# A written-out order of steps in an eight-core decoder kernel: where the tile splits and Pool's sums stand

## The chip, the cores and the metric

One Trainium2 chip; the kernel runs on all 8 cores at once. Each core has two of the 16 batch elements, so 128 rows of 512 values, and all the weights; the cores do not talk to each other. The metric is the device time in microseconds of the slowest core, the median of the runs.

## The reference

Four layers, each cross-attention and then a feed-forward part, each on a layer norm of x and added back through the tanh of a gate:

```
x = x + tanh(g_xattn[l]) * xattn_l(layernorm(x), ctx)      # l = 0..3
x = x + tanh(g_ffn[l])   * ffn_l(layernorm(x))
```

- Layer 0 attention: 32 heads of 128, 4 key heads, keys over context and latents; feed-forward with activations quantized to 8-bit steps, gate and up of 256, silu.
- Layer 1 attention: 32 heads, 8 key heads, rotary positions on queries and keys, a mask; feed-forward: a dense product plus 8 LoRA experts mixed by a softmax router over the batch mean.
- Layer 2 attention: 16 heads of 96, 4 key heads; feed-forward: dense plus the two best of 8 LoRA experts per token.
- Layer 3: autocorrelation through Fourier matrices with the 8 best lags; feed-forward with gate and up of 1376, silu.

## The kernel before

Everything is done in fp32 accuracy on a TensorE that takes fp32r operands: each weight tile (128 x 2048 at most, 65 of them) arrives by DMA in one of 7 `raw` slots and is then split in halves of columns. `HI` (ScalarE, `split_hi`) copies a half to fp32r, `LO` (VectorE, `split_lo`) subtracts that from the raw half to get the remainder. Both go to one of 4 `split` slots. A product (`three`) then runs hi x hi, and the two mixed terms. The DMA of tile i waits until both LO of tile i-7 are done; the HI of tile i waits until the product that used tile i-4 is done.

Each core's engines run their own queue in the order in which `plan()` lists the steps. Nothing is reordered at run time: an instruction that waits for a semaphore holds up all behind it on its engine. The list comes from strings: `START`, then for each of three layers `HEAD`, `BODY` (once per group p, letters for the steps), `TAIL` and `FEED`, then `MIX` and `FEED3` for the last layer. The words `hi` and `lo` take the next half tile of the queue, so they set only where the splits stand, and a step that needs a tile pulls in what is missing. Some lists carry `WARM:bank:n`, n transposes of the identity whose result nobody reads.

An attention layer works in groups of four query heads (8, 8 and 4 groups). The letters and steps, with the engines that take part:

- `q` QUERIES: TensorE projects; ScalarE copies (layers 0 and 2).
- `r` QROPE (layer 1): VectorE multiplies the projection by the cosine and sine tables from PSUM (three instructions, into `rotary0` and `rotary1`); Pool sums the two into `qn` (`rotated`). `KROPE` is the same for the keys.
- `t` QTURN: TensorE transposes; VectorE (layers 0 and 2) or ScalarE (layer 1) copies to QT.
- `s` SCORES: TensorE; VectorE takes the minimum per row (`bias`, a reduce from PSUM); ScalarE does four exponentials with their sums.
- `n` SCALE: VectorE's reciprocal (`sinv`), Pool multiplies the probabilities (`prob`).
- `w` PTURN: TensorE transposes, ScalarE copies to `PT`.
- `v` PV: TensorE multiplies by V; ScalarE copies the result from PSUM to OT (high half), VectorE subtracts (low half, `OT`, reads PSUM).
- `o` WO: the output product of the group, 12 matmuls, the last four of which need OT's low half.

PSUM has 8 banks with names (`q0 q1 t s0 s1 p v o`); a step that writes one waits until the last reader of it is done.

The part of the builder that runs the list on an engine is

```python
            for step in steps:
                if step[0] in handlers:
                    handlers[step[0]](step)
```

Of the kernel before, what the change touches and what calls it, by code (L numbers as in the profile page):

```python
# [245 lines left out]
def tiles_of(step):  # L246
# [30 lines left out]
    if kind == "DOWN3":  # L277
# [1379 lines left out]
```

## Time and profile before

| | us |
|---|---|
| median of 3 runs | 338.24 (337.98 to 349.66) |
| profiled execution, its time | 337.75 |
| its span, slowest core (6) | 335.8 |
| spans of the 8 cores | 333.6 to 335.8 |
| TensorE busy in the span | 298.2 (89%) |
| VectorE busy | 261.7 (78%) |
| ScalarE busy | 202.6 (60%) |
| Pool busy | 44.4 (13%) |
| DMA queue, share of 16 engines | 60.5% |

The timeline gives a start, a duration, the engine, the operation with its source line, and in brackets the idle time before it and what ended that. Where rows of one kind follow each other they are merged with a count. The ends of matmuls are modelled, so two rows of TensorE can overlap by 0.16 us. Stages of core 6 by time: start to 13.7 us; layer 0 to 103.7; its feed-forward part (the gated stage) to 128.4; layer 1 to 203; router stage to 225; layer 2 to 268; its feed-forward part to 280; Fourier stage to 304; last stage to the end.

### The profile page before, as it was taken

The page shows a single profiled execution, that of the slowest core. Times are in us where ns is not written, and L with a number is a line of the kernel's source. Part 1 is how long each engine was busy: PE and PEld are TensorE (multiplying, and loading weights), DVE is VectorE, ACT ScalarE, POOL GpSimd, SP SyncE. Part 2 cuts the span into 40 slices and gives each one's busy share as a digit, 9 for nine tenths or more (in the row PEclk, how much of TensorE's full clock was granted, in tenths as well). Part 3 has the DMA queues.
Part 4 walks back from the last instruction along what each step waited for, and adds up shares of the span by engine and source line. Part 5 has one row for each costly group of instructions (what it writes and reads, how often), then busy time and mean ns, then how long its engine had stood idle before and what let it go on. Part 6 is the DMA issues. An engine that isn't in the chain of part 4 may idle for free.

```text
span 335.8 us, 4662 instructions; the slowest of 8 cores (333.6 to 335.8 us)
## 1 busy us (share of the span) xinstructions
PE 298.2 (89%) x1606; PEld 245.7 (73%) x1606; DVE 261.7 (78%) x448; ACT 202.6 (60%) x408; POOL 44.4 (13%) x38
## 2 busy tenths in 40 slices
PE   1499999999999768998999988989989988888995
PEld 0488888878788656877888767779887657846783
DVE  3578658977898899899999679567786477986892
ACT  1787678689966345675978573436787454301760
POOL 0000120011302121333533010000023110000000
PEclk9999999999999786999999999999999999999999
DMA  7999999987499424669976525337766630600000
GB/s 185 325 349 317 348 337 343 343 286 270 165 302 325 155 100 166 244 227 286 339 260 221 187 96 187 126 128 218 235 238 216 209 125 0 221 1 0 3 0 31
DMA packets 11111, 68.10 MB, mean 203 GB/s; under 512 B 1360, under 2 KB 1744, under 8 KB 4048
## 3 DMA queue, kind: packets, MB, share of 16 engines
q1 hardware_dynamic: 11088, 67.81, 60.5%
q8 instruction: 13, 0.21, 0.3%
q14 instruction: 10, 0.08, 0.1%
HBM read 67.54 MB, written 0.26 MB: 202 GB/s over the span
## 4 chain that ended last, share of the span: by engine, by line
PE 47%; DVE 27%; ACT 14%; issue 7%; DMA 3%; POOL 2%; SPq 0%; ACTq 0%; DVEq 0%; POOLq 0%
PE bank_q L592 16%; PE bank_o L592 11%; DVE split L1148 10%; ACT prob L1026 6%; PE bank_s L592 5%; ACT split L957 3%; DMA raw<-in_weights 3%; DVE bias L1270 2%; PE bank_v L741 2%; PE bank_s L720 2%; POOL prob L1509 1%; PE bank_p L729 1%; DVE rotary L1231 1%; ACT OT L957 1%; DVE OT L1286 1%
## 5 line engine op out<-in xcount | busy, mean ns | idle before, releaser
L1148 DVE TENSOR_TENSOR split<-raw,split 128x1024 fp32r<-128x1024 f32 (+3 forms) x130 | 151.7, 1200 | 12.4 <-ACT split L957 12.0
L957 ACT ACTIVATE split<-raw 128x1024 fp32r<-128x1024 f32 (+3 forms) x130 | 124.1, 1001 | 23.4 <-DMA raw<-in_weights 10.0
L592 PE MATMUL bank_q<-split,zT 128*128 128x512 f32 (+2 forms) x312 | 79.7, 406 | 4.0 <-ACT zT L957 2.0
L592 PEld LDWEIGHTS bank_q<-split,zT 128*128 128x128 f32 x312 | 58.9, 197 | 17.4 <-ACT zT L957 3.1
L592 PE MATMUL bank_o<-split,OT 128*128 128x512 f32 (+1 forms) x240 | 61.1, 403 | 1.7 <-DVE OT L1286 0.9
L592 PEld LDWEIGHTS bank_o<-split,OT 128*128 128x128 f32 (+1 forms) x240 | 43.9, 189 | 11.9 <-DVE OT L1286 1.3
L1509 POOL TENSOR_TENSOR prob<-prob,sinv 128x512 f32<-128x512 f32 (+1 forms) x20 | 19.2, 960 | 175.6 <-DVE sinv L1279 175.6
L1026 ACT ACTIVATE prob<-bank_s,bias 128x128 f32<-128x128 f32 (+1 forms) x80 | 26.7, 346 | 23.9 <-DVE bias L1270 23.8
L1493 POOL TENSOR_TENSOR qn<-rotary 128x512 f32<-128x512 f32 x9 | 18.6, 2067 | 27.3 <-DVE rotary L1233 25.9
L741 PE MATMUL bank_v<-PT,V 128*128 128x256 f32 (+1 forms) x80 | 20.7, 381 | 1.0 <-ACT PT L957 0.7
L1286 DVE TENSOR_TENSOR OT<-bank_v,OT 128x512 fp32r<-128x512 f32 (+1 forms) x20 | 13.8, 688 | 9.5 <-ACT OT L957 9.5
L720 PE MATMUL bank_s<-KT,QT 128*128 128x128 f32 (+2 forms) x160 | 20.7, 272 | 0.0
L609 PEld LDWEIGHTS bank_v<-ident_sb 128*128 128x128 f32 x162 | 18.9, 192 | 1.2 <-issue 1.0
L720 PEld LDWEIGHTS bank_s<-KT,QT 128*128 128x128 f32 (+1 forms) x160 | 19.7, 192 | 0.2
L609 PE MATMUL bank_v<-ident_sb 128*128 128x128 f32 x162 | 19.1, 275 | 0.0
L1026 ACT ACTIVATION_READ_ACCUMULATOR prob<-bank_s,bias 128x1 f32 x80 | 16.3, 204 | 0.0
L741 PEld LDWEIGHTS bank_v<-PT,V 128*128 128x128 f32 (+1 forms) x80 | 13.6, 185 | 3.3 <-ACT PT L957 1.6
L957 ACT ACTIVATE PT<-bank_p 128x512 f32<-128x512 f32 x20 | 12.1, 607 | 4.7 <-PE bank_p L729 4.7
L957 ACT ACTIVATE zT<-bank_t 128x256 fp32r<-128x256 f32 x12 | 3.9, 380 | 18.2 <-PE bank_t L621 18.2
L729 PE MATMUL bank_p<-ident_sb,prob 128*128 128x128 f32 x80 | 12.4, 277 | 2.7 <-POOL prob L1509 2.7
L729 PEld LDWEIGHTS bank_p<-ident_sb,prob 128*128 128x128 f32 x80 | 9.4, 141 | 7.0 <-POOL prob L1509 5.6
L957 ACT ACTIVATE OT<-bank_v 128x512 fp32r<-128x512 f32 (+1 forms) x20 | 12.1, 603 | 3.2 <-PE bank_v L741 3.2
(195 smaller groups left out, 351.3 us busy)
## 6 DMA issues: line engine op xcount, KB each, us to landing
raw<-in_weights SPq DMA_DIRECT2D x54, 1024.0 KB, 8.2
raw<-in_weights SPq DMA_DIRECT2D x7, 768.0 KB, 5.3
inv<-in_ffn SPq DMA_DIRECT2D x1, 1152.0 KB, 23.1
four<-in_fourier SPq DMA_DIRECT2D x1, 896.0 KB, 10.5
rope_sb<-in_rope SPq DMA_DIRECT2D x1, 512.0 KB, 20.6
raw<-in_weights SPq DMA_DIRECT2D x1, 512.0 KB, 4.3
raw<-in_weights SPq DMA_DIRECT2D x1, 384.0 KB, 3.2
route_sb<-in_route SPq DMA_DIRECT2D x1, 324.0 KB, 9.6
```

The lines of the kernel that those rows point to most:

```text
L592: mm = pe.matmul(out, lhs[i][a], rhs[i][b], start=first and i == a == b == 0, stop=last and i == len(lhs) - 1 and (a, b) == passes[2][:2])
L609: pe.matmul(bank[name][:, 0:P], ident[:, :], ident[:, :], start=True, stop=True)
L720: mm = pe.matmul(bank[o][:, t * n:(t + 1) * n], QT[g % 2][0:hd, t * P:(t + 1) * P], KT[0:hd, k0:k0 + n], start=lay != 1, stop=lay != 1 or ...
L729: mm = pe.transpose(bank["p"][:, t * P:(t + 1) * P], prob[g % 2][:, t * P:(t + 1) * P], ident[:, :])
L741: mm = pe.matmul(bank["v"][0:hd, b * n:(b + 1) * n], V[:, v0:v0 + hd], PT[:, b * n:(b + 1) * n], start=True, stop=True)
L957: act.activation(dst, src, ACT.Copy, **scaled).then_inc(act_done, one(step, event))
L1026: ins = act.activation(dst, bank["s%d" % (g % 2)][:, t * n:(t + 1) * n], ACT.Exp, bias=bias[:, c:c + 1], scale=-1.0, accum_out=ssum[:, c:c ...
L1148: dve.tensor_tensor(w[:, 1, half(i, h)], raw[i % RAW_SLOTS][:, half(i, h)], f(w[:, 0, half(i, h)]), ALU.subtract).then_inc(dve_done, one(s ...
L1270: dve.tensor_reduce(bias[:, c:c + G], bank["s%d" % (g % 2)][:, 0:G * n].rearrange("p (t k) -> p t k", t=G), AX_X, ALU.min).then_inc(dve_do ...
L1286: dve.tensor_tensor(lo, bank["v"][0:hd, :].rearrange("p (b g q) -> p b g q", b=BC, g=G), f(hi), ALU.subtract).then_inc(dve_done, one(step, ...
L1493: pool.tensor_tensor(dst[:, :], turned[0][:, :], turned[1][:, :], ALU.add).then_inc(pool_done, one(step, "out"))
L1509: pool.tensor_tensor(pr, pr, inv, ALU.mult).then_inc(pool_done, one(step, "p"))
```

## The change

The strings are written anew. Every step keeps its instructions; the order of TensorE's steps is the same, but for the counts of the warm-up steps; the tiles come in the same order. What changes is where HI and LO stand among the other steps of ScalarE and VectorE, and with them a few steps relative to each other. `START`, `HEAD`, `BODY`, `TAIL`, `FEED0` to `FEED3` and `MIX` are all rewritten so, which makes two lines fewer: all later line numbers are smaller by two. Of the table the start, the groups' strings and the gated stage's, where the counts of the warm-up steps go from 9 and 12 to 11 and 15:

```diff
-START = """hi LN:a0 TURN:a0 hi lo lo SPREAD:a0 TURN:ctx GATES hi SPREAD:ctx hi hi lo"""
+START = """LN:a0 TURN:a0 hi GATES hi lo SPREAD:a0 lo TURN:ctx hi SPREAD:ctx hi lo hi"""
...
-BODY = ("""hi lo q lo w s o t n v hi x hi lo lo hi""",
-        """q w hi s lo n r o lo lo hi hi t v hi lo""",
-        """lo lo q w hi s lo o n t v hi""")
+BODY = ("""lo hi q lo w s o t n v hi hi hi hi x lo lo""",
+        """hi lo q w s lo n o r t hi lo v lo hi hi""",
+        """lo q w hi s lo n o t v hi""")
...
-FEED0 = """lo lo OUT:0 LN:f0 hi VALUES:1:1 lo hi hi KEYS:1:1 hi hi WARM:p:9:0 hi QUANT0 lo hi QTURN0:0 KROPE:0 lo
-    QTURN0:1 lo GATE0 QUANT0I hi hi WARM:p:12:1 KROPE:1 KTURN:0 QTURN0:2 lo DOWN0 KTURN:1 LN:a1 TURN:a1 hi hi lo
-    lo"""
+FEED0 = """lo OUT:0 LN:f0 VALUES:1:1 hi KEYS:1:1 hi hi hi lo WARM:p:11:0 QUANT0 lo QTURN0:0 lo QTURN0:1 KROPE:0 lo
+    GATE0 QUANT0I WARM:p:15:1 hi hi KTURN:0 QTURN0:2 hi hi KROPE:1 lo hi DOWN0 KTURN:1 hi LN:a1 TURN:a1 lo hi"""
...
```

The first place is VectorE in layer 1, from the reciprocal of group 1 on: the rotary products of group 3 (`rotary0`, `rotary1`), which Pool then sums, and what follows them. Before:

```order
L1279 RECIPROCAL sinv<-ssum 128x4
L1231 TENSOR_TENSOR rotary0<-bank_q1,cossin_q 128x512
L1232 TENSOR_TENSOR rotary1<-bank_q1,cossin_q 128x4x64
L1233 TENSOR_TENSOR rotary1<-bank_q1,cossin_q 128x4x64
L1148 TENSOR_TENSOR split2<-raw2,split2 128x1024 x2
L1286 TENSOR_TENSOR OT0<-bank_v,OT0 128x2x4x64
L1148 TENSOR_TENSOR split3<-raw3,split3 128x1024
L1270 TENSOR_REDUCE bias<-bank_s0 128x4
```

and now:

```order
L1277 RECIPROCAL sinv<-ssum 128x4
L1229 TENSOR_TENSOR rotary0<-bank_q1,cossin_q 128x512
L1230 TENSOR_TENSOR rotary1<-bank_q1,cossin_q 128x4x64
L1231 TENSOR_TENSOR rotary1<-bank_q1,cossin_q 128x4x64
L1146 TENSOR_TENSOR split2<-raw2,split2 128x1024
L1284 TENSOR_TENSOR OT0<-bank_v,OT0 128x2x4x64
L1146 TENSOR_TENSOR split2<-raw2,split2 128x1024
L1146 TENSOR_TENSOR split3<-raw3,split3 128x1024
L1268 TENSOR_REDUCE bias<-bank_s0 128x4
```

OT's low half (L1286, now L1284) went between the two halves of the tile in `split2`, and a half of the tile in `split3` came ahead of the minimum; the groups after this one have the same pattern, one split, OT, two splits.

The second place is ScalarE at the end of layer 1, from the exponentials of group 5 (`prob1`) on, with the copies of QT for groups 6 and 7. Before:

```order
L1026 ACTIVATE prob1,ssum<-bank_s1,bias 128x64 x4
L957 ACTIVATE split2<-raw3 128x1024
L957 ACTIVATE split3<-raw4 128x1024
L957 ACTIVATE QT0<-bank_t 128x512
L957 ACTIVATE OT0<-bank_v 128x2x4x64
L957 ACTIVATE split3<-raw4 128x1024
L957 ACTIVATE PT<-bank_p 128x512
L1026 ACTIVATE prob0,ssum<-bank_s0,bias 128x64 x4
L957 ACTIVATE QT1<-bank_t 128x512
L957 ACTIVATE split0<-raw5 128x1024
L957 ACTIVATE OT1<-bank_v 128x2x4x64
L1026 ACTIVATE prob1,ssum<-bank_s1,bias 128x64 x4
```

and now:

```order
L1024 ACTIVATE prob1,ssum<-bank_s1,bias 128x64 x4
L955 ACTIVATE QT0<-bank_t 128x512
L955 ACTIVATE split2<-raw3 128x1024
L955 ACTIVATE OT0<-bank_v 128x2x4x64
L955 ACTIVATE split2<-raw3 128x1024
L955 ACTIVATE split3<-raw4 128x1024
L955 ACTIVATE PT<-bank_p 128x512
L1024 ACTIVATE prob0,ssum<-bank_s0,bias 128x64 x4
L955 ACTIVATE QT1<-bank_t 128x512
L955 ACTIVATE split3<-raw4 128x1024
L955 ACTIVATE OT1<-bank_v 128x2x4x64
L955 ACTIVATE split0<-raw5 128x1024
L1024 ACTIVATE prob1,ssum<-bank_s1,bias 128x64 x4
```

The copy of QT stands right behind the exponentials, OT's high half behind one split, and the splits come after them.

The third place is ScalarE at the start: the first tile (`split0`), the turned latents (`zT`) and the gates. Before:

```order
L957 ACTIVATE split0<-raw0 128x1024
L957 ACTIVATE zT<-bank_t 128x256 x2
L957 ACTIVATE split0<-raw0 128x1024
L980 ACTIVATE hid<-zT 128x16x64
L957 ACTIVATE ctxT<-bank_t 128x256 x2
L986 ACTIVATE tanh_gates<-gates_sb 128x8
```

and now:

```order
L955 ACTIVATE zT<-bank_t 128x256 x2
L955 ACTIVATE split0<-raw0 128x1024
L984 ACTIVATE tanh_gates<-gates_sb 128x8
L955 ACTIVATE split0<-raw0 128x1024
L978 ACTIVATE hid<-zT 128x16x64
L955 ACTIVATE ctxT<-bank_t 128x256 x2
```

The copies of `zT` went ahead of the first split and the gates' tanh between the two halves.

## Rows read from the trace of the kernel before

**Rows 1.** Cores: span and mean granted clock.

```profile
core 2: 334.0 us, clock 0.990
...
core 6: 335.8 us, clock 0.985
```

**Rows 2.** Windows of core 6: gated stage, one group of layer 1. Columns: us, busy (instructions).

```profile
103.70:128.40 24.70, 18.43 (x105) 15.37 (x103) 22.77 (x51) 11.04 (x17) 7.32 (x5) 0.85 0.55 189
...
163.90:172.16 8.26, 8.26 (x47) 6.98 (x46) 8.03 (x11) 6.66 (x16) 2.76 (x2) 1.00 0.83 301
```

**Rows 3.** Timeline, layer 1, two groups. Columns: start, us, engine, [idle before <-releaser].

```profile
160.26 0.69 DVE L1286 TENSOR_TENSOR OT<-bank_v,OT 128x512 fp32r<-128x512 f32 x1 [0.28 <-ACT OT L957]
...
160.87 1.33 DVE L1148 TENSOR_TENSOR split<-raw,split 128x1024 fp32r<-128x1024 f32 x1
...
165.28 1.21 DVE L1148 TENSOR_TENSOR split<-raw,split 128x1024 fp32r<-128x1024 f32 x1
...
165.50 2.14 POOL L1493 TENSOR_TENSOR qn<-rotary 128x512 f32<-128x512 f32 x1 [0.73 <-PE bank_v L741]
...
166.41 2.32 DVE L1148 TENSOR_TENSOR split<-raw,split 128x1024 fp32r<-128x1024 f32 x1
```

**Rows 4.** Timeline, layer 1, group of the first output product.

```profile
150.51 3.45 DVE L1148 TENSOR_TENSOR split<-raw,split 128x1024 fp32r<-128x1024 f32 x2
...
151.63 2.11 PE L592 MATMUL bank_o<-split,OT 128*128 128x512 f32 x8
...
154.62 0.50 PE L592 MATMUL bank_o<-split,OT 128*128 128x512 f32 x1 [0.88 <-DVE OT L1286]
```

**Rows 5.** Timeline, end of layer 1, by engine.

```profile
189.18 0.38 PE L713 MATMUL bank_s<-far,one_r 128*128 128x256 f32 x1 [0.63 <-ACT QT L957]
...
194.79 0.66 PE L729 MATMUL bank_p<-ident_sb,prob 128*128 128x128 f32 x4 [0.17 <-POOL prob L1509]
...
196.13 1.13 PE L741 MATMUL bank_v<-PT,V 128*128 128x256 f32 x4 [0.69 <-ACT PT L957]
...
186.90 0.41 DVE L1270 TENSOR_REDUCE bias<-bank_s 128x4 f32<-128x256 f32 x1
...
187.34 0.31 ACT L1026 ACTIVATE prob<-bank_s,bias 128x64 f32<-128x64 f32 x1 [2.64 <-DVE bias L1270]
...
188.93 0.61 POOL L1509 TENSOR_TENSOR prob<-prob,sinv 128x256 f32<-128x256 f32 x1 [4.77 <-DVE sinv L1279]
...
193.23 1.50 POOL L1509 TENSOR_TENSOR prob<-prob,sinv 128x256 f32<-128x256 f32 x1 [3.69 <-DVE sinv L1279]
```

**Rows 6.** Timeline, start.

```profile
12.60 1.09 PE L621 MATMUL bank_t<-ident_sb,ctx_sb 128*128 128x128 f32 x4 [4.56 <-DVE zT L1195]
...
16.96 2.94 ACT L957 ACTIVATE split<-raw 128x1024 fp32r<-128x1024 f32 x3
...
18.50 5.75 PE L592 MATMUL bank_s<-split,hid 128*128 128x512 f32 x24
```

**Rows 7.** Timeline, gated stage: core 6, then core 2.

```profile
113.86 3.65 PE L771 MATMUL bank_v<-split,qT 128*128 128x256 f32 x16 [1.12 <-ACT qT L1052]
...
117.55 0.88 DVE L1331 SCALAR_TENSOR_TENSOR gu<-bank_v,sc,inv 128x256 f32<-128x256 f32 x2 [0.89 <-PE bank_v L771]
...
112.91 2.14 PE L771 MATMUL bank_v<-split,qT 128*128 128x256 f32 x16 [1.11 <-ACT qT L1052]
...
115.66 0.86 DVE L1331 SCALAR_TENSOR_TENSOR gu<-bank_v,sc,inv 128x256 f32<-128x256 f32 x2
```

**Rows 8.** Windows of core 6: its two stretches at half clock.

```profile
113.94:117.36 3.42, 3.42 (x17) 3.42 (x18) 2.72 (x2) 0.00 (x0) 1.59 (x1) 0.50 0.20 48
...
124.18:131.01 6.83, 4.75 (x14) 3.50 (x15) 6.44 (x17) 3.15 (x5) 2.25 (x3) 0.50 0.52 196
```

**Rows 9.** Timeline, router stage and last stage.

```profile
215.35 0.60 ACT L957 ACTIVATE hT<-bank_v 128x512 fp32r<-128x512 f32 x1 [1.94 <-PE bank_v L845]
...
330.17 1.16 PE L592 MATMUL bank_o<-split,hT 128*128 128x512 f32 x4 [0.46 <-ACT hT L957]
```

More of the change, by code:

```diff
@@ L279, in tiles_of @@
     return []
-START = """hi LN:a0 TURN:a0 hi lo lo SPREAD:a0 TURN:ctx GATES hi SPREAD:ctx hi hi lo"""
-HEAD = ("""hi QUERIES:0:0 lo hi lo VALUES:0:0 lo hi VALUES:0:1 hi lo hi hi lo hi lo KEYS:0:0 lo lo lo KEYS:0:1
+START = """LN:a0 TURN:a0 hi GATES hi lo SPREAD:a0 lo TURN:ctx hi SPREAD:ctx hi lo hi"""
+HEAD = ("""lo hi QUERIES:0:0 VALUES:0:0 hi hi lo lo hi VALUES:0:1 lo hi lo KEYS:0:0 hi hi lo lo lo lo KEYS:0:1
     QTURN:0:0 hi""",
-        """BLANK lo QUERIES:1:0 hi QUERIES:1:1 hi QROPE:0 lo QROPE:1 QTURN:1:0 hi lo""",
-        """lo SPREAD:a2 hi lo lo QUERIES:2:0 VALUES:2:0 VALUES:2:1 hi lo hi lo hi lo hi KEYS:2:0 KEYS:2:1 lo QTURN:2:0
-    hi hi""")
@@ L310 @@
-MIX = """hi LN:a3 lo hi FORWARD3 lo WARM:v:4:6 hi hi INVERSE3 WARM:v:28:7 lo LAGS3 WTURN3 lo lo MIX3 lo lo RESULT3
-    WARM:v:7:8"""
-FEED3 = """LN:f3 TURN:f3 GATE3:0 hi hi lo GATE3:1 hi hi lo lo GATE3:2 lo HTURN3:0 hi hi lo GATE3:3 hi hi lo lo HTURN3:1
-    lo GATE3:4 HTURN3:2 hi GATE3:5 HTURN3:3 hi DOWN3:0 lo lo HTURN3:4 DOWN3:1 HTURN3:5 ADD3 DOWN3:2"""
+        """BLANK QUERIES:1:0 lo lo hi hi QROPE:0 lo QROPE:1 QUERIES:1:1 hi QTURN:1:0""",
+        """lo SPREAD:a2 QUERIES:2:0 VALUES:2:0 VALUES:2:1 hi hi hi lo lo lo hi lo KEYS:2:0 KEYS:2:1 hi hi QTURN:2:0 lo""")
@@ new lines @@
+BODY = ("""lo hi q lo w s o t n v hi hi hi hi x lo lo""",
+        """hi lo q w s lo n o r t hi lo v lo hi hi""",
+        """lo q w hi s lo n o t v hi""")
+TAIL = ("""lo QUERIES:0:7 hi ROPE PTURN:0:5 SCORES:0:6 WO:0:4 lo hi hi SCALE:0:6 QTURN:0:7 lo PV:0:5 PTURN:0:6 hi
+    SCORES:0:7 SCALE:0:7 WO:0:5 lo hi lo lo lo hi PV:0:6 lo KEYS:1:0 hi lo PTURN:0:7 hi WO:0:6 lo PV:0:7 hi hi
+    lo lo VALUES:1:0 WO:0:7 hi""",
+        """PTURN:1:5 SCORES:1:6 QTURN:1:7 WO:1:4 lo lo SCALE:1:6 hi PV:1:5 hi SCORES:1:7 PTURN:1:6 lo hi WO:1:5
+    SCALE:1:7 PV:1:6 lo lo PTURN:1:7 hi PV:1:7 lo WO:1:6 hi WO:1:7 lo hi hi""",
+        """lo QUERIES:2:3 hi SCORES:2:2 PTURN:2:1 QTURN:2:3 WO:2:0 lo hi SCALE:2:2 lo hi PV:2:1 PTURN:2:2 hi SCORES:2:3
+    lo lo SCALE:2:3 PV:2:2 WO:2:1 hi lo hi PTURN:2:3 lo WO:2:2 PV:2:3 hi lo WO:2:3 hi hi lo hi""")
@@ new lines @@
+BESIDE = """- - MASK HOT - -"""
+FEED0 = """lo OUT:0 LN:f0 VALUES:1:1 hi KEYS:1:1 hi hi hi lo WARM:p:11:0 QUANT0 lo QTURN0:0 lo QTURN0:1 KROPE:0 lo
+    GATE0 QUANT0I WARM:p:15:1 hi hi KTURN:0 QTURN0:2 hi hi KROPE:1 lo hi DOWN0 KTURN:1 hi LN:a1 TURN:a1 lo hi"""
+FEED1 = """OUT:1 LN:f1 lo WARM:v:11:3 TURN:f1 lo MEAN1 LORA1 hi lo ROUTE1 SCORE1 COEF1 hi hi lo BASE1 hi HTURN1 BASE1LO
+    lo lo hi UP1 hi ADD1 WARM:v:14:4 hi LN:a2 hi lo TURN:a2 lo lo"""
+FEED2 = """OUT:2 CONTEXT3 BIAS2 LN:f2 TURN:f2 lo ROUTE2 BASE2 lo HTURN2 BASE2LO ADD2 WARM:v:15:5"""
@@ L316, in step_of @@
+MIX = """hi hi LN:a3 lo hi hi FORWARD3 hi WARM:v:7:6 hi INVERSE3 lo lo LAGS3 WARM:v:28:7 lo lo lo WTURN3 MIX3 RESULT3
+    WARM:v:5:8"""
+FEED3 = """LN:f3 TURN:f3 GATE3:0 hi lo GATE3:1 hi lo GATE3:2 HTURN3:0 hi hi hi hi lo lo lo lo GATE3:3 HTURN3:1 hi
+    GATE3:4 hi lo lo hi hi HTURN3:2 GATE3:5 lo HTURN3:3 lo DOWN3:0 HTURN3:4 DOWN3:1 HTURN3:5 ADD3 DOWN3:2"""
 def step_of(word):
```

10 lines of the change are left out of this document (removed).

## Prediction

> **What bounds the kernel now.** I read the cores first: they lie within 2.2 us of each other, and those that show one stretch less at half clock are the short ones [rows 1]. Then the busy times by stage: in a steady group of layer 1 TensorE is busy for all of the 8.26 us and VectorE for 8.03 of them, while the gated stage behind layer 0 leaves TensorE idle for 6 of 24.7 us [rows 2]. So a reordering is worth only what TensorE waits, and the bound has to be read place by place, in the timeline of each engine. The waits that are left are of two kinds. In the feed-forward stages they belong to serial chains whose steps no order shortens. In layer 1 they are VectorE being late. There the reader is to see two things. VectorE's split costs 1.21 us alone, but the second split behind the rotary products takes 2.32 us, and Pool's sum beside them takes 2.14 us [rows 3]. And TensorE's first output product (`WO:1:0`) stops after 8 of its 12 matmuls for the low half of OT, which stands behind these two splits, 3.45 us together [rows 4]. At the end of the layer nothing of the query projections is left to fill TensorE, and VectorE's minimum comes at 186.90 though the scores were there at about 184; ScalarE waits 2.64 us for it, and the delay comes back on TensorE three times [rows 5].
>
> **The change, part by part.** Same instructions, other places. Only the counts of the warm-up steps differ: five more in the gated stage, one fewer in the rest together. The tiles keep their order, and so does SP's queue. Layer 0's groups keep theirs on every engine.
>
> *Start.* ScalarE now copies the turned latents before the first tile's half instead of behind it, and TensorE turned the context only at 12.60, directly ahead of the first query matmuls [rows 6]. Now that is done before the tile arrives, and the queries can start when ScalarE has copied the tile's second half, 12.6 instead of 13.3: 0.7 us. The next product needs the second tile's first-half and second-half copies. The latter is the first of the three that start at 16.96, so it ends at about 18.0 as before, and TensorE came to that product at 18.50 [rows 6]: 0.5 us survive. The gates' small step moves ahead of the second half; its data comes at about the same time as the tile, so it costs 0.1 at most. I take −0.5 (0 to −0.7; 0 where the clock rises early and the tile is waited for anyway).
>
> *Gated stage.* The split of the down tile goes ahead of the key rotation, so that Pool's sum meets one split instead of two. VectorE comes 0.6 to 1.1 us sooner to the gate's output. On core 6 this is worth nothing, since TensorE needs 3.65 us for the gate product at half clock and VectorE waits 0.89 us for it, until 117.55; on core 2 it takes 2.14 us and VectorE is the late one, at 115.66 [rows 7]. Against it, ScalarE's last half of the gate tile now stands behind the value copy, which waits for TensorE; from their places in the timeline VectorE will idle some 0.5 us before that split, but Pool's product of the quantizer then runs in the hole, which it would otherwise have taken from the next operation: +0.1. I take −0.3 (0 to −1.6, the last if the first slow stretch goes too).
>
> *Layer 1, fourth group.* Behind the rotary products there is now one split, then OT's low half from PSUM, then the other split. The nearest row is the one group where it stood so already: OT's half took 0.69 beside Pool's sum and the split behind it 1.33 instead of 2.32 [rows 3]. So OT's half comes at about 151.7 to 152.4, before TensorE wants it at 153.5. The hole of 0.88 us between the modelled end and the next matmul (1.04 from start to start) closes [rows 4]: −1.0.
>
> The Trainium skill ("SBUF — State Buffer", section "SBUF: two separate sides") says that VectorE with two SBUF inputs and GpSimd take a shared pair of ports in turn, whoever starts first for its whole instruction. By that rule the split behind OT's half would still wait for the last 0.5 us of Pool's sum, where the nearest row shows 0.12; VectorE would win 0.5 us per group instead of 1.0. Both leave TensorE's 1.0 us here as it is.
>
> *Layer 1, the five groups after it.* TensorE is full there [rows 2], so VectorE's gain only lets it be early: 0. What covers it: the order on ScalarE also changes. The copy of QT now follows the exponentials at once and waits there for TensorE's transposes, about 1.5 us; behind it queue a half tile (1.0 us, as three in a row take 2.94 [rows 6]), OT's high half and three more. OT's high half then comes some 0.6 us later than now, and VectorE waits about 1.1 us for it, nearly all that it wins from Pool. It reaches the minimum when TensorE's scores are ready, with 0.1 us to spare, and the exponentials end 3.7 us before TensorE wants the probabilities. So the cover holds; if it did not, see the second rival.
>
> *End of layer 1.* I followed the new order with today's durations. QT for group 6 is copied 0.9 sooner, so its scores start 0.4 sooner; the split between them and the minimum is no longer stretched: the minimum comes at 185.2 instead of 186.90, and the exponentials at 185.8 instead of 187.34. Scores of group 7 then start at 187.7 instead of 189.18 (−1.5). The last reciprocal now has OT's half behind it and no split, so Pool's scaling takes about 0.6, as it did on this shape at 188.93, instead of 1.50. The transposes behind it come at 192.9 instead of 194.79, and the last product with V at 194.2 instead of 196.13 [rows 5]: −1.9 in all (−0.9 if only the idle times in the rows go, 0.63 + 0.17 + 0.69, less what comes back; −2.5 if nothing does).
>
> *The rest.* Behind layer 1 ScalarE does three half tiles of 768 columns between the router's exponentials and the copy of hT that TensorE waits for; they end at about 215.6, the copy started at 215.35 [rows 9]: +0.2 (0 to +0.5). Around it, in layer 2, the Fourier stage and the last stage, splits move to where the engines idled. I followed the last stage: gate block 3 comes 1.4 us later on VectorE, block 4 sooner, and the halves that TensorE waits for are ready 0.2 to 0.4 us ahead. The last wait, for ScalarE's copy of the last chunk [rows 9], stays: 0. The warm-up transposes fall into idle time: 0.
>
> Sum: −0.5 − 0.3 − 1.0 − 1.9 + 0.2 = −3.5 us. The profiled execution took 337.75 us, 1.95 over its span; the median of the three runs is 338.24. I take the sum off the median: **334.7 us**, own range 332.8 to 336.6.
>
> **Rivals.**
> *The slow clock goes.* In both stretches at half rate, 3.42 and 6.83 us, TensorE was busy for 3.42 and 4.75 us [rows 8]. The new order warms it with 11 and 15 steps instead of 9 and 12 just there. Without the first stretch the gate product takes 1.5 us less [rows 7] and VectorE, early now, can use all of it: 1.6 more than I took. Without the second, half of 4.75, less the waits for other engines between, is 1.5. That gives 331.6. For it: core 2 has no first stretch with the old order, with the same gaps. Against: the gaps between the quantizer's steps stay as long as they were, and the slow stretch has to go on all eight cores. The Trainium skill ("TensorE: Matmul & The Clock Gate", section "What's actually happening") says that the gate follows how busy the array has been, and looks at times of its own, not the kernel's; by it more warm-up helps some cores and not others, while the slowest core sets the time.
> *The gain is eaten by ScalarE.* Its wait for the transposes makes OT's high half late. With only 0.1 us to spare, 0.4 us more per group over five groups makes VectorE late for the end, which then keeps about 0 to 1 of its 1.9 us, and the fourth group's hole opens again in the next: 337.5.
> *Slower.* In the last stage four half tiles now stand on ScalarE before gate block 3 and three before the copy of chunk pair 2. If a copy of them is late by its own length (1.0), TensorE stops before `DOWN3:1` for the low halves, where I count 0.2 to 0.4 us of margin; with the same at the hT copy and the two transposed copies at the end of layer 2 and in the gated stage, four places by 1.0 to 1.6 each, about 6 us less the 3.5: 341. It decides from 0.4 us of lateness on.
>
> **How the numbers follow.** Forecast 0.57, slow clock gone 0.13, eaten 0.20, slower 0.10. The range takes in both first rivals with their bounds: 331.2 to 338.6. A change of 2% is 6.8 us, about what a measurement of this kernel can tell from no change; 331.5 would be the mark. Faster by more than that: 0.11 (most of the first rival, a little of the forecast). Slower: 0.03. Within: 0.86.
>
> **What would show it.** In the profile after: ctx transposes before 12 us; the split and Pool's sum in layer 1 at 2.14 still for Pool (it still meets the first split), but no split of 2.3; `WO:1:0` without its hole; steady groups of 8.26 us with VectorE idle about 1 us before OT; Pool's last scaling of layer 1 at 0.6; layer 1 shorter by 2.9 between its first queries and its last output product; then stages of the same length. Wrong if the groups are longer than 8.3, if a stage behind layer 1 grows by more than 0.5, or if the spans follow the clock's stretches more than the order.

## The result and the profile after

| | us |
|---|---|
| kernel before, median (337.7 to 349.66, 5 runs) | 337.98 |
| changed kernel, median (334.44 to 365.29, 5 runs) | 335.78 |
| ratio, 95% interval | 0.9928 (0.9904 to 0.9953) |
| profiled execution after, its time | 336.26 |
| its span, slowest core (6) | 334.3 |
| predicted (range) | 334.7 (331.2 to 338.6) |

The change wins 2.4 us, less than 2%; the prediction was 3.5. Left out of every ratio, of the times given for the experiments and of their mean spans are the runs in which cores of a die had a lower granted clock for most of the time (365.29 is one), and where none or too few others are left, beside the kernel before or of the experiment itself, no ratio is given.

**The cores**, to be read against [rows 1]: one core is 3 us longer than the others.

```profile
core 2: 331.5 us, clock 0.994
...
core 6: 334.3 us, clock 0.984
```

**The windows** of core 6, as [rows 2]: the gated stage, and one round of VectorE in layer 1, from one reciprocal to the next.

```profile
104.68:129.18 24.50, 19.38 (x115) 16.52 (x113) 21.05 (x51) 12.82 (x19) 6.91 (x5) 0.86 0.63 222
...
164.53:172.19 7.66, 7.66 (x41) 6.44 (x40) 7.43 (x11) 6.64 (x15) 2.75 (x2) 1.00 0.90 323
```

The window of 8.26 us in [rows 2] was such a round of VectorE too, in the kernel before from one of these rows to the other:

```profile
163.90 0.18 DVE L1279 RECIPROCAL sinv<-ssum 128x4 f32<-128x4 f32 x1 [0.23 <-ACT prob L1026]
...
172.16 0.18 DVE L1279 RECIPROCAL sinv<-ssum 128x4 f32<-128x4 f32 x1 [0.23 <-ACT prob L1026]
```

It is not the length of a group. TensorE's group is 8.35 us long in both kernels, from one output product to the next (161.11 and 169.46 before), and now:

```profile
161.00 3.05 PE L590 MATMUL bank_o<-split,OT 128*128 128x512 f32 x12
...
169.35 3.05 PE L590 MATMUL bank_o<-split,OT 128*128 128x512 f32 x12
```

So VectorE's round was 0.09 us shorter than TensorE's group before, and is 0.69 shorter now. Where the prediction and the expectations below say groups of 8.26, the measured length is 8.35. There are three such full groups behind the first output product, where the prediction counts five.

**The start**, timeline of core 6, against [rows 6]. The gates' tanh waits 1.55 us for its load, and the second half of the first tile stands behind it:

```profile
9.87 1.06 ACT L955 ACTIVATE split<-raw 128x1024 fp32r<-128x1024 f32 x1 [1.21 <-DMA raw<-in_weights]
...
12.48 0.21 ACT L984 ACTIVATE tanh_gates<-gates_sb 128x8 f32<-128x8 f32 x1 [1.55 <-DMA gates_sb<-in_gates]
...
13.79 5.46 PE L590 MATMUL bank_q<-split,zT 128*128 128x512 f32 x12 [2.07 <-ACT split L955]
```

**A steady group**, timeline of core 6, VectorE and then Pool, against [rows 3]. The split of 2.32 is gone; the one behind OT takes 1.72, and VectorE's whole round falls from 8.26 to 7.66:

```profile
159.37 1.23 DVE L1146 TENSOR_TENSOR split<-raw,split 128x1024 fp32r<-128x1024 f32 x1
...
160.52 0.68 DVE L1284 TENSOR_TENSOR OT<-bank_v,OT 128x512 fp32r<-128x512 f32 x1
...
161.12 1.72 DVE L1146 TENSOR_TENSOR split<-raw,split 128x1024 fp32r<-128x1024 f32 x1
...
159.54 2.21 POOL L1491 TENSOR_TENSOR qn<-rotary 128x512 f32<-128x512 f32 x1 [0.74 <-DVE rotary L1231]
```

**The first output product**, against [rows 4]. The twelve matmuls are one row now, without the hole:

```profile
152.63 3.06 PE L590 MATMUL bank_o<-split,OT 128*128 128x512 f32 x12
...
152.79 0.68 DVE L1284 TENSOR_TENSOR OT<-bank_v,OT 128x512 fp32r<-128x512 f32 x1
```

**The end of layer 1**, against [rows 5], by engine. The minimum comes at 185.03, Pool's last scaling takes 0.61, and TensorE's last product with V waits 1.07 us:

```profile
187.61 0.47 PE L711 MATMUL bank_s<-far,one_r 128*128 128x256 f32 x1
...
192.87 0.60 PE L727 MATMUL bank_p<-ident_sb,prob 128*128 128x128 f32 x4
...
194.53 1.10 PE L739 MATMUL bank_v<-PT,V 128*128 128x256 f32 x4 [1.07 <-DVE OT L1284]
...
185.03 0.42 DVE L1268 TENSOR_REDUCE bias<-bank_s 128x4 f32<-128x256 f32 x1
...
193.69 0.69 DVE L1284 TENSOR_TENSOR OT<-bank_v,OT 128x512 fp32r<-128x512 f32 x1 [2.37 <-ACT OT L955]
...
185.52 0.32 ACT L1024 ACTIVATE prob<-bank_s,bias 128x64 f32<-128x64 f32 x1
...
193.06 0.60 ACT L955 ACTIVATE OT<-bank_v 128x512 fp32r<-128x512 f32 x1 [0.52 <-PE bank_v L739]
...
193.56 0.59 ACT L955 ACTIVATE PT<-bank_p 128x512 f32<-128x512 f32 x1
...
191.41 0.61 POOL L1507 TENSOR_TENSOR prob<-prob,sinv 128x256 f32<-128x256 f32 x1 [2.92 <-DVE sinv L1277]
```

**The gate product** of core 6, against [rows 7]. The granted clock still falls to half here, 0.58 us behind the product's start; the window is that stretch.

```profile
115.56:118.97 3.41, 3.41 (x19) 3.41 (x18) 1.80 (x4) 0.14 (x1) 2.13 (x1) 0.50 0.75 293
...
114.98 3.29 PE L769 MATMUL bank_v<-split,qT 128*128 128x256 f32 x16 [1.12 <-ACT qT L1050]
...
118.32 0.88 DVE L1329 SCALAR_TENSOR_TENSOR gu<-bank_v,sc,inv 128x256 f32<-128x256 f32 x2 [1.61 <-PE bank_v L769]
```

**Router and last stage**, against [rows 9]:

```profile
213.90 0.58 ACT L955 ACTIVATE hT<-bank_v 128x512 fp32r<-128x512 f32 x1
...
328.67 2.33 PE L590 MATMUL bank_o<-split,hT 128*128 128x512 f32 x9 [0.45 <-ACT hT L955]
```

The clearest view was one that I worked out from the timelines: the time from the start of one TensorE step to the start of a later one, the median of the 8 cores. The cores agree within 0.03 us on most of them, so a tenth of a microsecond can be placed, though a whole run is known to 0.8 only.

| us from ... to ... | before | after |
|---|---|---|
| WO:1:0 to the query transposes behind it | 4.03 | 2.90 |
| from there to PTURN:1:5 (three groups of 8.35 and the way into the end) | 26.37 | 26.37 |
| PTURN:1:5 to WO:1:6 | 14.88 | 13.40 |
| WO:1:6 to the first queries of layer 2 | 27.19 | 27.36 |
| from there to the last product (DOWN3:2) | 106.07 | 106.00 |

These sum to −2.51. What comes ahead of them differs by core and is the subject of half of the experiments: from the gated stage's first warm-up transposes (WARM:0, directly ahead of the quantized tile's) to WO:1:0, 42.3 to 43.4 before and 41.8 to 43.4 after, with the half-clock stretches.

### The profile page after: what moved, and what is told of

It is laid out like the page before. It is cut to its first block, busy times and chain, and to the rows that moved or that the text cites. A ratio compares the mean times of both kernels' runs of the same rounds, so it can differ in the third digit from the quotient of the medians.

```text
span 334.3 us, 4678 instructions; the slowest of 8 cores (331.1 to 334.3 us)
## 1 busy us (share of the span) xinstructions
PE 299.1 (89%) x1614; PEld 247.3 (74%) x1614; DVE 257.9 (77%) x448; ACT 201.8 (60%) x408; POOL 43.2 (13%) x38
## 4 chain that ended last, share of the span: by engine, by line
PE 57%; DVE 21%; ACT 11%; issue 5%; DMA 3%; POOL 2%; SPq 0%; ACTq 0%; DVEq 0%; POOLq 0%
PE bank_q L590 18%; PE bank_o L590 16%; DVE split L1146 6%; PE bank_s L590 5%; ACT prob L1024 4%; PE bank_v L739 3%; DMA gates_sb<-in_gates 3%; PE bank_s L718 3%; ACT split L955 3%; DVE bias L1268 2%; PE bank_p L727 2%; ACT OT L955 1%; POOL qn L1491 1%; DVE x_sb L1140 1%; POOL prob L1507 1%
## 5 line engine op out<-in xcount | busy, mean ns | idle before, releaser
L1146 DVE TENSOR_TENSOR split<-raw,split 128x1024 fp32r<-128x1024 f32 (+3 forms) x130 | 149.3, 1182 | 18.7 <-ACT split L955 18.3
L590 PEld LDWEIGHTS bank_q<-split,zT 128*128 128x128 f32 x312 | 59.1, 197 | 19.9 <-ACT zT L955 3.1
L1507 POOL TENSOR_TENSOR prob<-prob,sinv 128x512 f32<-128x512 f32 (+1 forms) x20 | 18.3, 914 | 173.8 <-DVE sinv L1277 173.8
L1284 DVE TENSOR_TENSOR OT<-bank_v,OT 128x512 fp32r<-128x512 f32 (+1 forms) x20 | 13.7, 686 | 7.8 <-ACT OT L955 7.8
L607 PE MATMUL bank_v<-ident_sb 128*128 128x128 f32 x160 | 18.8, 275 | 0.0
L1268 DVE TENSOR_REDUCE bias<-bank_s 128x4 f32<-128x512 f32 (+1 forms) x20 | 11.5, 576 | 2.8 <-PE bank_s L718 2.7
```

The lines of the kernel that those rows point to most:

```text
L590: mm = pe.matmul(out, lhs[i][a], rhs[i][b], start=first and i == a == b == 0, stop=last and i == len(lhs) - 1 and (a, b) == passes[2][:2])
L607: pe.matmul(bank[name][:, 0:P], ident[:, :], ident[:, :], start=True, stop=True)
L1146: dve.tensor_tensor(w[:, 1, half(i, h)], raw[i % RAW_SLOTS][:, half(i, h)], f(w[:, 0, half(i, h)]), ALU.subtract).then_inc(dve_done, one(s ...
L1268: dve.tensor_reduce(bias[:, c:c + G], bank["s%d" % (g % 2)][:, 0:G * n].rearrange("p (t k) -> p t k", t=G), AX_X, ALU.min).then_inc(dve_do ...
L1284: dve.tensor_tensor(lo, bank["v"][0:hd, :].rearrange("p (b g q) -> p b g q", b=BC, g=G), f(hi), ALU.subtract).then_inc(dve_done, one(step, ...
L1507: pool.tensor_tensor(pr, pr, inv, ALU.mult).then_inc(pool_done, one(step, "p"))
```

## Experiments

The kernel before ran beside each set, on three chips; its median was 337.72, 360.52 and 338.00. "Mean span" is over all cores of the runs that count: 334.8 for the kernel before (21 runs; mean of the slowest cores 335.9), 331.9 for the changed one (4 runs; slowest 333.6).

**Layer 1 alone.** The kernel before with `HEAD[1]`, `BODY[1]` and `TAIL[1]` of the changed one (one word moved from one to the other end for the counts):

```diff
-        """q w hi s lo n r o lo lo hi hi t v hi lo""",
+        """hi lo q w s lo n o r t hi lo v lo hi hi""",
```

> The kernel before with layer 1's strings alone from the changed kernel (group, first and last part); start, layer 0, the gated stage and all behind layer 1 as before. Theory one, the gain is the order inside layer 1: the hole of the first output product goes (1.1 us), the end of the layer is 1.5 us shorter, five groups between stay at 8.26 us, in all 2.6 us between the first queries of layer 1 and its last output product, so the kernel takes 335.3 us (334.9 to 335.8), no more than the changed one. Theory two, the gain came with the gated stage or with the clock: then less than half of it shows here, 336.8 or more, and the steps inside layer 1 keep their distances where the clock is the same.

335.17 us (3 runs), ratio 0.9919 (0.9903 to 0.9935). The distances are 2.90, 26.37, 13.40, and all others as before. Theory one holds: layer 1 alone brings the gain, within the interval all of it. Mean span 332.1, which is 2.7 less than before, where the distances add up to 2.6.

**Start alone**, on the kernel before:

```diff
-START = """hi LN:a0 TURN:a0 hi lo lo SPREAD:a0 TURN:ctx GATES hi SPREAD:ctx hi hi lo"""
+START = """LN:a0 TURN:a0 hi GATES hi lo SPREAD:a0 lo TURN:ctx hi SPREAD:ctx hi lo hi"""
```

> The kernel before with the start's string alone from the changed kernel. Theory one, the gates' load holds ScalarE: the first query product starts at 12.9 to 13.8 us and the product with V 0.3 to 1.0 us later than in the kernel before; 338.3 to 339.0 us. Theory two, that of the prediction (the gates cost 0.1, the early copies win): 0.5 shorter, 337.5. Theory three, it is the rise of the clock alone: 338.0 and the product with V at 17.1 to 18.5 as before.

337.72 us, ratio 0.9999 (0.9985 to 1.0013). The queries started at 11.8 to 12.7, earlier than theory one said, the product with V at 16.8 to 17.9, which lies within what cores with the old start show (16.3 to 18.8 in two profiles). The interval reaches from −0.5 to +0.4 us, so the time alone just fails to exclude the prediction's 0.5; the mean span is 334.7, 0.1 less than before, and the margins below say the same. Refuted is my first reading of the trace after, that the gates' wait costs 0.3 to 1.0 on every core.

**Gates back**, on the changed kernel:

```diff
-START = """LN:a0 TURN:a0 hi GATES hi lo SPREAD:a0 lo TURN:ctx hi SPREAD:ctx hi lo hi"""
+START = """LN:a0 TURN:a0 hi hi lo SPREAD:a0 lo TURN:ctx GATES hi SPREAD:ctx hi lo hi"""
```

> The changed kernel with one step of the start put back: the gates' tanh on ScalarE stands behind the copy of the turned context again, not between the two halves of the first tile. Theory one, the gates' load holds ScalarE: the second half of the first tile then follows the first at once (starts at about 10.9 us instead of 11.6 to 12.6), the first query product starts at 12.0 to 12.3 instead of 12.9 to 13.8, and the product with V behind it at 16.9 to 17.6 instead of 17.9 to 19.0; the whole kernel is 0.7 to 1.8 us shorter than the changed one, 334.0 to 335.1. Theory two, the late rise of the clock at the start or the arrival of the second tile sets the start: the product with V stays at 17.9 to 19.0 whatever the gates do, and the time stays at 335.8.

335.35 us, ratio 0.9926 (0.9909 to 0.9942): the changed kernel's. The product with V came at 16.3 to 18.0, earlier than theory two's figures; its cause holds, the second tile. Here is core 1 of this kernel, ScalarE's splits and TensorE's two first products:

```profile
9.46 2.00 ACT L955 ACTIVATE split<-raw 128x1024 fp32r<-128x1024 f32 x2 [0.69 <-DMA raw<-in_weights]
...
11.61 4.52 PE L590 MATMUL bank_q<-split,zT 128*128 128x512 f32 x12
...
15.40 1.04 ACT L955 ACTIVATE split<-raw 128x1024 fp32r<-128x1024 f32 x1
...
16.59 3.75 PE L590 MATMUL bank_s<-split,hid 128*128 128x512 f32 x15 [0.46 <-ACT split L955]
```

Both halves of the first tile now go through in one piece and the queries start at 11.61; but the product with V starts at 16.59, right behind the second tile's last split, which ends at 16.44. Over the profiles the product starts on average 0.34 us behind that split with the old start (16 cores; 0.36 over 24, with those of the next experiment, which has the old start too), 0.23 with the new (56) and 0.16 with the gates back (24); the smallest that any core shows is 0.14. So the second tile sets the start on most cores, and no order of the first tile could win more than some 0.2 on average; the new one won 0.1, where I said 0.5. WARM:0, 90 us on, stands at 107.61, 107.55 and 107.37 on average, but the second tile's split itself ended at 17.42, 17.36 and 17.16, so most of these differences came with the tile's arrival. On core 6 of the profile above the margin was 1.1 us: the queries started at 13.79, its matmuls still followed each other by 0.43 us until 19.9 and only then by 0.23, and the product with V started at 19.04. Four cores in all show such a margin, two of them with the old start.

**The gated stage alone**, on the kernel before (with one `lo` at either end for the counts):

```diff
-FEED0 = """lo lo OUT:0 LN:f0 hi VALUES:1:1 ...
+FEED0 = """lo lo OUT:0 LN:f0 VALUES:1:1 hi KEYS:1:1 hi hi hi lo WARM:p:11:0 QUANT0 lo QTURN0:0 ... lo hi lo"""
```

> The kernel before with the gated stage's string alone from the changed kernel (order and warm-up counts; two splits of VectorE more in it, so that the counts at its end are those of before). Theory one, the new order of that stage wins nothing by itself and only makes the extra half-clock stretch rarer: it falls from two thirds of the cores to a third or less, the mean span of the cores falls by 0.2 to 0.4 from 334.8, the slowest core's less, and the time stays within 0.3 of 337.7. Theory two, the prediction's: VectorE meets Pool's sum once less, so the stage is 0.3 shorter on every core whatever its clock; 337.4. Theory three, the stage takes the clock away from half of the cores' stretches and gives the slowest core 1 us: 336.7.

Only two runs count, 339.00 and 339.75, so there is no ratio. Their time and their mean span, 335.4, are above the kernel before, where all three theories had them equal or lower. Of the 0.6 in the mean span some 0.5 is there before the stage begins (WARM:0 at 108.2 on average, 107.7 in the kernel before). The extra half-clock stretch did get rarer, on 3 of 16 cores, as theory one says; a gain of 0.3 on every core, theory two's, isn't seen. More can be read from all profiles together, from WARM:0 to the first queries of layer 1 and from there to WO:1:0:

| | gated stage | opening of layer 1 | sum, mean | worst core |
|---|---|---|---|---|
| old order, 24 cores | 19.51 | 23.51 | 43.01 | 43.62 |
| new order, 72 cores | 18.72 | 24.07 | 42.79 | 44.74 |

"New order" is here the new order with the new warm-up counts. The stage itself is 0.8 shorter, but the opening of layer 1 behind it is 0.56 longer, and the half-clock stretch can account for it. It began at 120 to 124 us with the old order, and at 121 to 128 with the new one. These are windows of core 1 over its stretch in the last two kernels below (both have the new order): first where it came late, then where it came early.

```profile
125.22:132.05 6.83, 6.57 (x15) 4.69 (x16) 6.06 (x14) 1.98 (x4) 0.00 (x0) 0.50 0.35 110
```

```profile
121.46:128.29 6.83, 5.01 (x15) 3.66 (x16) 6.44 (x17) 3.98 (x6) 1.99 (x3) 0.50 0.57 196
```

Late, it lies on the dense query products, and TensorE is busy in it for 6.57 us instead of 5.01. The two cores took 18.04 + 25.09 = 43.13 and 18.83 + 23.14 = 41.97 us over the two stages. A stretch of the same length thus costs 1.2 us more or less by what TensorE has to do in it. Whether the order or the counts put it late is open: the eight cores of the next kernel, new order with the old counts, took 19.07 + 23.33 = 42.40 on average and 43.36 at worst, less than either row of the table, and only two of them had it begin behind 125.

**Warm-up counts.** The changed kernel with 9 and 12 warm-up transposes instead of 11 and 15, and the kernel before with 11 and 15:

```diff
-... hi lo WARM:p:11:0 QUANT0 ... QUANT0I WARM:p:15:1 hi hi KTURN:0 ...
+... hi lo WARM:p:9:0 QUANT0 ... QUANT0I WARM:p:12:1 hi hi KTURN:0 ...
```

> The changed kernel with the warm-up counts of the gated stage as before (9 and 12 instead of 11 and 15), nothing else. In the runs so far a core is long by one more half-clock stretch (10.2 us in all instead of 6.8) on 57 of 88 core spans of the kernel before and on 6 of 32 of the changed one. Theory one, the warm-up counts do that: here it is back at half of the cores or more, the mean span is 0.4 to 0.6 us over the changed kernel's 331.9. Theory two, the places of the splits and of the value copy in that stage do it, or nothing does and the cores fell so: it stays at a fifth, the mean span at 331.9, the time at 335.7.

335.58 us (3 runs), mean span 332.0. Cores with a mean clock below 0.987, the mark of a third half-clock piece: 11 of 24, between the 18 of 112 of the changed kernel and the two nearest to it and the 96 of 168 of the kernel before. On the same chip the two kernels below, with the new counts, had 4 of 40. So the new counts go with fewer extra stretches, but the mean span doesn't tell them apart: 332.0 and 331.9.

> The kernel before with the warm-up counts 11 and 15 in the gated stage, nothing else. Theory one, the counts decide the extra half-clock stretch: it falls from two thirds of the cores to a fifth, the mean span from 334.8 to 334.3, and the time by 0.2 to 0.5 from 337.7. Theory two, they do nothing: two thirds of the cores, 337.7. Either way far from the 6 us at most that the prediction's rival of the clock was worth on all cores.

It has no run that counts, so the converse wasn't seen.

**OT behind both splits again**, on the changed kernel:

```diff
-        """hi lo q w s lo n o r t hi lo v lo hi hi""",
+        """hi lo q w s lo n o r t hi lo lo v hi hi""",
```

> The changed kernel with one pair exchanged in the group of layer 1: OT's low half stands behind both splits again on VectorE instead of between them; ScalarE's order is untouched. Theory one, this place is what closed the hole of the first output product: the distance from WO:1:0 to the transposes behind it is 4.0 us again instead of 2.9, the five groups stay at 8.26, the end of the layer stays as in the changed kernel; 336.8 (1.1 over it). Theory two, it is the order of ScalarE (QT first): the distance stays at 2.9 and the time at 335.7. Theory three, VectorE has no slack in the groups after: they grow beyond 8.3 and the time goes to 338 or more.

337.76 and 335.54 us (2 runs), mean span 333.6, which is 1.7 over the changed kernel. The distance is 4.18, and the hole is back (core 0, TensorE, then VectorE):

```profile
155.53 1.20 PE L590 MATMUL bank_o<-split,OT 128*128 128x512 f32 x4 [1.02 <-DVE OT L1284]
...
151.43 3.45 DVE L1146 TENSOR_TENSOR split<-raw,split 128x1024 fp32r<-128x1024 f32 x2
...
154.80 0.68 DVE L1284 TENSOR_TENSOR OT<-bank_v,OT 128x512 fp32r<-128x512 f32 x1
```

TensorE's groups stay at 8.35, VectorE's round is 8.26 again, and the end grows by 0.48 (13.89). Theory one, with 1.28 + 0.48 instead of 1.1: the place between the splits is also worth something at the end. ScalarE's order, which was not touched, does nothing for the hole. The other 1.0 us of the end stays with this kernel, so it comes from something else in the strings of layer 1.

**A shorter sum on Pool**, on the changed kernel; it leaves out three quarters of the sum's columns:

```diff
-                pool.tensor_tensor(dst[:, :], turned[0][:, :], turned[1][:, :], ALU.add)
+                h = slice(0, P)
+                pool.tensor_tensor(dst[:, h], turned[0][:, h], turned[1][:, h], ALU.add)
```

> The changed kernel with Pool's rotary sums over 128 of the 512 columns only (the rest of the rotated queries and keys keeps old values, so that part of the computation is left out). Pool's sum falls from 2.14 to about 0.55 us. Theory one, VectorE's split meets Pool's sum in part and TensorE is the bound of the five groups: the split behind OT's low half falls from 1.72 to 1.21, the groups stay at 8.26 us, and the end of the layer wins 0.2 at most; 335.5. Theory two, VectorE sets the groups' length: they fall below 8.2 and the time by more than 0.5. Theory three, Pool's sum itself is on the path of the query transposes at the end: the distance from PTURN:1:5 to WO:1:6 falls by 0.5 or more.

334.12 us (3 runs), mean span 331.1. The groups stay at 8.35 and the end is 13.23 (−0.17): theory one for these two. But the sum took 1.31 and not 0.55, and the kernel is 0.8 us shorter in the mean span, of which the end explains 0.17. Most of the rest lies between the first queries of layer 1 and WO:1:0. On cores whose last half-clock stretch ahead of it is only 3.41 us long, this part takes 22.9 to 23.0 here and 23.7 to 23.8 with the whole sum. TensorE waits for Pool's sum there, in the first groups; core 2 of the changed kernel, then core 3 of this one:

```profile
143.58 0.66 PE L697 MATMUL bank_t<-ident_sb,qn 128*128 128x128 f32 x4 [0.52 <-POOL qn L1491]
...
142.70 0.66 PE L697 MATMUL bank_t<-ident_sb,qn 128*128 128x128 f32 x4 [0.15 <-POOL qn L1492]
```

So Pool's sum is on the path in the opening of the layer, which neither the prediction nor the expectation has. Core 0, Pool and then VectorE, in a later group:

```profile
162.62 1.31 POOL L1492 TENSOR_TENSOR qn<-rotary 128x128 f32<-128x128 f32 x1 [0.73 <-PE bank_v L739]
...
162.39 1.21 DVE L1146 TENSOR_TENSOR split<-raw,split 128x1024 fp32r<-128x1024 f32 x1
...
164.33 2.35 DVE L1146 TENSOR_TENSOR split<-raw,split 128x1024 fp32r<-128x1024 f32 x2
```

The split runs from 162.39 to 163.60, and Pool's sum ends at 163.93, 0.33 behind it; in the changed kernel it ends 1.15 behind (159.37 + 1.23 = 160.60 and 161.75). The numbers fit a sum that waits for the whole split and then takes 0.33 or 1.15. And the split behind OT, which starts at 161.12, ends 1.09 after Pool's sum has: it waited 0.63 for the rest of it (in the short sum's kernel the splits behind OT take 2.35 for two, without a wait), while OT's half, which has one operand in PSUM, ran beside the sum in its usual 0.68.

**The end as before**, on the changed kernel, with `TAIL[1]` of the kernel before and one `lo` more behind it:

```diff
-        """PTURN:1:5 SCORES:1:6 QTURN:1:7 WO:1:4 lo lo SCALE:1:6 hi PV:1:5 hi SCORES:1:7 PTURN:1:6 lo hi WO:1:5 ...
+        """PTURN:1:5 SCORES:1:6 QTURN:1:7 WO:1:4 hi lo SCALE:1:6 PV:1:5 SCORES:1:7 PTURN:1:6 hi SCALE:1:7 lo ... lo""",
```

> The changed kernel with the last part of layer 1 as in the kernel before (one split of VectorE more at its end, for the counts); start, groups and all else as in the changed kernel. Theory one, the last part's own order brings most of the 1.48 us at the end of the layer: the distance from PTURN:1:5 to WO:1:6 goes back to 14.5 to 14.9. Theory two, the groups' order brings it, since it leaves VectorE one split further before the minimum of group 6: the distance stays at 13.4 to 13.7. The hole of the first output product stays closed in either (2.90).

336.12 us, ratio 0.9946 (0.9928 to 0.9965). The end keeps its 13.40: theory two, it is the groups' order that reaches the minimum of group 6 early. VectorE comes into the end earlier by its shorter rounds, and between the last rotary products and that minimum it had three splits before (two from 181.81 on, one at 185.76) and has two now (181.23 and 183.90). The second fits the 1.0 us that `ot_back` left; no run has it alone. The 0.5 that this kernel loses is behind it (27.87 instead of 27.36 to the queries of layer 2), where the additional split stands ahead of the layer norm on VectorE; that this split is the reason was not tried by itself.

**Later stages as before**, on the changed kernel (all strings behind layer 1):

```diff
-FEED1 = """OUT:1 LN:f1 lo WARM:v:11:3 TURN:f1 lo MEAN1 LORA1 hi lo ROUTE1 SCORE1 COEF1 hi hi lo BASE1 hi HTURN1 ...
+FEED1 = """OUT:1 LN:f1 WARM:v:11:3 TURN:f1 hi lo MEAN1 lo LORA1 hi hi ROUTE1 SCORE1 COEF1 BASE1 HTURN1 lo BASE1LO ...
```

> The changed kernel with the strings of all stages behind layer 1 as before (router stage, layer 2, Fourier stage, last stage). Theory one, they are worth nothing but the late copy of hT: the router stage is 0.15 us shorter than in the changed kernel and every other distance between steps of TensorE is the same within 0.05 us; 335.6 us. Theory two, that something there gained and something lost: stages differ by 0.5 or more with opposite signs. Theory three, that the splits moved there are what was won: 337 or more.

334.95 us (4 runs), ratio 0.9918 (0.9901 to 0.9934); 27.20 and 106.07, as in the kernel before. Theory one: +0.16 in the router stage and −0.07 in all the rest.

**What adds up**, and the other bank. Gates back and later stages as before:

> Start with the gates' step put back, layer 0, gated stage and layer 1 of the changed kernel, all behind layer 1 as before. If what the separate runs showed adds up: the router stage 0.15 shorter than in the changed kernel, the other late stages 0.07 longer, the start 0.3 to 0.8 shorter on those cores whose clock rises early; mean span 331.6, time 335.0 (334.4 to 335.4). Rival: the clock's stretches set the slowest core, and the time is that of the changed kernel, 335.4 to 335.8.

335.25 us, ratio 0.9923 (0.9901 to 0.9946), mean span 331.7. The rival holds: the distances are there (27.19), the time doesn't show them. Then the last product with V in a bank of its own:

```diff
+def pv_bank(step):
+    return "q1" if step[1:] == (1, 7) else "v"
...
-        return me("v", "dve", "lo")
+        return me(pv_bank(step), "dve", "lo")
```

> The same, and the last product with V in layer 1 is written to PSUM bank q1 instead of v. Theory one: at the end of layer 1 this product waits in the changed kernel for VectorE to read group 6's result out of bank v (OT's low half, which queues behind ScalarE's high half), 0.35 us after the probabilities are copied; in another bank it starts as soon as they are: the distance from PTURN:1:7 to WO:1:6 falls from 2.42 to 2.08, and the time by 0.3 against the same kernel with bank v. Theory two: ScalarE's copy of the probabilities sets it, and the distance stays.

334.80 us, ratio 0.9905 (0.9889 to 0.9921), mean span 331.4: the shortest kernel here that computes everything, though its interval overlaps that of the same kernel with bank v. PTURN:1:7 to WO:1:6 is 2.12 instead of 2.42, on every core. Core 0, TensorE, ScalarE, VectorE:

```profile
193.52 1.13 PE L744 MATMUL bank_q<-PT,V 128*128 128x256 f32 x4 [0.74 <-ACT PT L960]
...
192.87 0.59 ACT L960 ACTIVATE PT<-bank_p 128x512 f32<-128x512 f32 x1
...
193.01 0.69 DVE L1289 TENSOR_TENSOR OT<-bank_v,OT 128x512 fp32r<-128x512 f32 x1 [2.35 <-ACT OT L960]
```

The product starts at 193.52 behind the copy of the probabilities (until 193.46) and no longer behind OT's half (until 193.70). Theory one.

## Point by point

- **What bounds it:** right. TensorE's waits, not busy time, are what an order can win, and layer 1 had them.
- **Start, −0.5:** missed; 0.1 on average. The failed step is "0.5 us survive", with its companion that the gates' data "comes at about the same time as the tile". On core 6 the load is issued at 2.57 and takes 9.89 us, so it lands at 12.46, 2.6 us behind the tile; ScalarE waits for it between 0 and 1.55 us on the eight cores, and that holds back the queries. And the product behind them waits for the second tile's last split in any case. I had read the margin on core 6 alone (18.50 against a split that ended at 18.00), where the matmuls still followed each other by 0.43 us until 18.2; the average core had 0.34, and 0.14 of that is always there.
- **Gated stage, −0.3:** −0.2 on the mean of cores, nothing or worse on the slowest; the two runs with this stage alone came out above the kernel before. I priced the stage's own holes (it did get 0.8 shorter) and not where the half-clock stretch lands.
- **Fourth group, −1.0:** right, −1.13. OT's half came at 152.79, a little later than I said, still before TensorE wanted it.
- **Pool's sum and the split:** the prediction took 1.33 for the split behind OT, from the nearest row. 1.72 was measured, and VectorE's round won 0.6, not 1.0. The Trainium skill ("SBUF — State Buffer", section "SBUF: two separate sides") gives the shared ports to one whole instruction at a time. The prediction drew from it a wait of 0.5 us for that split and a gain of 0.5 per group; this trace agrees, with 0.63 and 0.60, and so does the short sum above.
- **Five groups, 0:** right, 0.00, in three groups of 8.35 and not five of 8.26. TensorE's time stays and VectorE gains on it, 0.69 us a group. The cover came as predicted, only not at once: in the first of these groups VectorE reaches the minimum (162.76) 1.57 us behind the end of the scores, in the second 0.88, in the third 0.19, where I had said 0.1 to spare. Behind them, on the way into the end, ScalarE's copy of QT waits 1.41 us for the transposes (I said 1.5) and VectorE 0.84 for OT's high half (I said 1.1):

```profile
176.89 1.00 PE L718 MATMUL bank_s<-KT,QT 128*128 128x64 f32 x8
...
178.08 0.41 DVE L1268 TENSOR_REDUCE bias<-bank_s 128x4 f32<-128x256 f32 x1
...
181.23 0.60 ACT L955 ACTIVATE QT<-bank_t 128x512 f32<-128x512 f32 x1 [1.41 <-PE bank_t L697]
...
183.29 0.69 DVE L1284 TENSOR_TENSOR OT<-bank_v,OT 128x512 fp32r<-128x512 f32 x1 [0.84 <-ACT OT L955]
```

- **End of layer 1, −1.9:** −1.48. Taken against PTURN:1:5, which stood at −0.11: the minimum −1.76 (I said −1.7), scores of group 7 −1.46 (−1.5), the scaling 0.61 (0.6), the last transposes −1.81 (−1.9), all right. The last step failed: the product with V −1.49 instead of −1.9. It needs PSUM bank v, which VectorE empties only after ScalarE's copy of OT: PV:1:6 ends, 0.60 for the copy, 0.69 for the half, and only then can PV:1:7 start. I had asked "what is late next" of the probabilities alone.
- **Router +0.2, rest 0:** right, +0.17 and −0.07.
- **Rivals:** the clock's stretches became fewer (18 of 112 cores with the lower mean clock, in the changed kernel and its two nearest relatives, instead of 96 of 168) and later, and this moved the slowest core little; so much for 331.6. ScalarE ate nothing: the three groups and their way into the end took 26.37, as before. No stage behind layer 1 grew by 0.5; the slower rival is out. The Trainium skill's rule on the gate ("TensorE: Matmul & The Clock Gate", section "What's actually happening"), that it keeps times of its own, fits what the profile shows: on the eight cores of the changed kernel the last half-clock stretch begins anywhere from 122.7 to 125.9 us, with one order for all of them.

In sum: 2.51 in fixed distances, some 0.2 on the mean of the gated stage, 0.1 at the start make 2.8, against 2.9 between the mean spans, 2.3 between those of the slowest cores and 2.4 in the time by the ratio. The forecast of 3.5 was 1.1 too much by that ratio: 0.4 of it is the start and 0.4 the end of the layer, against 0.1 more at the fourth group and 0.1 in the late stages; 0.1 is the gated stage. The remaining 0.4 is that the slowest core gains less than the mean: it lags 1.7 us behind the mean in the changed kernel and 1.1 in the one before. In the profile after this is core 6, 2.9 us behind the other seven; 1.8 of it is there at WARM:0 (109.26 against 107.43) and 1.1 comes by WO:1:0 (43.36 against 42.24), with late queries, a late full clock and two half-clock stretches. Why this falls on one core more often now stays open.

## To carry to other kernels

Measure a reordering by distances between steps on one engine, core by core: they are steady to some hundredths where the whole run scatters by a microsecond. Measure each engine's round by itself too: VectorE's and TensorE's differed here by 0.09 us, and a window set by one is not the length of the other. When you close a wait, write down every resource that the next step needs, its PSUM bank too, and who empties it; and when a step moves ahead of a DMA's landing, read the landing time from the trace instead of assuming it. A gain ahead of a shared second input (here the second tile) or ahead of a stretch at half clock may be no gain.

## What was not expected of the hardware

- By these rows VectorE's split of two SBUF operands and Pool's sum don't overlap at all: the second waits for the whole first, and the wait counts as its busy time. 2.14 us for a sum is 0.99 of waiting and 1.15 of work; a quarter of the columns took 1.31 and not a quarter of 2.14. OT's half, which reads PSUM, is not held up (0.68).
- Half-clock stretches of the same 6.83 us cost 1.2 us more where TensorE was busy for 6.57 us in them than where it was busy for 5.01.
